# One unrolled plan of attention units in which two kinds of unit are mixed

### What is the reference?

```python
# first attention, x is (4, 1024, 128)
Q, K, V = proj(Wq, bq), proj(Wk, bk), proj(Wv, bv)      # 4 * 16 heads of 8
_, top_idx = jax.lax.top_k(jnp.linalg.norm(Q, axis=2), 204)
Q_sel = jnp.take_along_axis(Q, top_idx[:, :, None], axis=1)
attn = softmax(einsum('bud,bld->bul', Q_sel, K) * 8 ** -0.5)
out_full = zeros.at[rows, top_idx].set(einsum('bul,bld->bud', attn, V))
x = layernorm(x + (out_full @ Wo.T + bo))
# second attention, quarter e of the tokens uses m = 128 >> e features
q, k, v = (einsum('bnm,dm->bnd', layernorm(x_e) [..., :m], w[:, :m]) + b for each quarter)
attn_out = softmax(q @ k.T * 128 ** -0.5) @ v           # 8 heads of 16
x = layernorm(x + (x + attn_out[..., :m] @ o_w[:m, :m].T + o_b[:m]))
```

### Which lines change?

All segments and loops give way to one list of 96 units that every engine walks, with all wait counts worked out from it as constants. The order is: 8 first-attention units ("lead"), 12 more with the between steps of batch 0 ("second"), then the second-attention units of batches 0 and 1 with the last 12 first-attention units among them, two second units to one first, as long as these last (8 in the first mix, 4 in the second); then batches 2 and 3 of the second attention alone. The value buffers v1_all and v2_all get second copies, laid over q_tokens_all and two batches of xT, which are set by GpSimd. The copy of the guard rows moves from VectorE to ScalarE. The splitting of the second q and k in three bf16 parts moves to ScalarE (roundings) and GpSimd (differences).

```diff
-PREPARE = [(17, "v", 0), (18, "v", 1)]
-BETWEEN_1 = [(2, "at", 0), (3, "at", 1), (4, "y", 0), (5, "y", 1), (6, "norm1", 0), (9, "norm2", 0), (10, "stats2", 0), (12, "norm3", 0),
...
-    plan = [("first", 1, {"after": L1, "prepare": True}),
-            ("loop1", B - 1, {"layer": L1, "after": L1, "prepare": True}),
-            ("last1", 1, {"layer": L1, "after": L2, "between": True}),
-            ("head2", 1, {"layer": L2, "after": L2, "between": True}),
-            ("loop2", B - 2, {"layer": L2, "after": L2, "between": True, "finish": True}),
-            ("last2", 1, {"layer": L2, "finish": True}),
-            ("end", 1, {"finish": True})]
+def mixed(twos, ones):
+
+    out = []
+    for i in range(0, len(twos), 2):
+        out += twos[i:i + 2] + ones[i // 2:i // 2 + 1]
     return out
...
+ONES = [u for b in range(B) for u in attention(L1, b)]
+SECOND_UNITS = 12
+STRETCHES = [("lead", ONES[:PAIRS]),
+             ("second", ONES[PAIRS:PAIRS + SECOND_UNITS]),
+             ("mix0", mixed(attention(L2, 0), ONES[PAIRS + SECOND_UNITS:][:H2])),
+             ("mix1", mixed(attention(L2, 1), ONES[PAIRS + SECOND_UNITS:][H2:])),
+             ("third", attention(L2, 2)),
+             ("last", attention(L2, 3))]
+UNITS = [u for _, units in STRETCHES for u in units]
...
+STEPS_AT = {
+    "second": [(0, 1, "v", 0, 2), (0, 3, "v", 1, 2),
+               (2, 0, "at", 0, 0), (2, 1, "at", 1, 0), (2, 2, "y", 0, 0), (2, 3, "y", 1, 0), (3, 0, "norm1", 0, 0),
+               (3, 3, "norm2", 0, 0), (4, 0, "stats2", 0, 0), (4, 3, "norm3", 0, 0), (5, 0, "xt", 0, 0), (5, 1, "xt", 1, 0),
+               (5, 2, "q2", 0, 0), (5, 3, "q2", 1, 0), (6, 0, "k2", 0, 0), (6, 0, "q_first", 0, 0), (6, 1, "k2", 1, 0),
+               (6, 2, "k_first", 0, 0), (7, 0, "q_second", 0, 0), (7, 1, "v2", 0, 0), (7, 2, "k_second", 0, 0),
+               (7, 3, "v2", 1, 0), (9, 1, "v", 0, 3), (9, 3, "v", 1, 3)],
...
+def mixed_steps(b):
+
+    return [(1, 0, "at", 0, b), (1, 1, "at", 1, b), (2, 0, "y", 0, b), (2, 1, "y", 1, b), (3, 0, "norm1", 0, b),
+            (5, 0, "norm2", 0, b), (6, 0, "stats2", 0, b), (8, 0, "norm3", 0, b), (9, 0, "xt", 0, b), (9, 1, "xt", 1, b),
+            (10, 0, "q2", 0, b), (10, 1, "q2", 1, b), (11, 0, "q_first", 0, b), (11, 0, "k2", 0, b), (11, 1, "k2", 1, b),
+            (12, 0, "k_first", 0, b), (12, 1, "q_second", 0, b), (13, 0, "v2", 0, b), (13, 1, "k_second", 0, b),
+            (13, 1, "v2", 1, b)]
...
-        v1_all = sb("v1_all", [P, PAIRS, TT, 2, VW])
-        v2_all = sb("v2_all", [P, H2, TT, VW])
+        v1_first = sb("v1_all", [P, PAIRS, TT, 2, VW])
+        v2_first = sb("v2_all", [P, H2, TT, VW])
+        v1_all = [v1_first, q_all[:, :, :].rearrange("p b t -> p (b t)").rearrange("p (g t h d) -> p g t h d", g=PAIRS, t=TT, h=2)]
+        v2_all = [v2_first, xT_all[:, 1:3, :].rearrange("p b t -> p (b t)").rearrange("p (h t d) -> p h t d", h=H2, t=TT)]
...
+            for u in range(N):
+                if UNITS[u].layer.one and UNITS[u].no1 + 3 < len(ONES):
+                    gather_rows(UNITS[u].no1 + 3)
+                if u and UNITS[u - 1].layer.one:
+                    scatter_rows(u - 1)
+                for name, *what in POOL_STEPS.get(u, ()):
+                    todo[name](*what)
...
+            def guard_copy(u):
+                w = UNITS[u].layer.qw
+                act.wait_ge(x_mm, X_NO["guard", u] + 1)
+                act.activation(g_row[:, u % RING, 0:w], xbank_b[0:GUARD * QTS, 0:w], ACT.Copy).then_inc(x_read, 1)
...
+            for u in range(N):
+                if UNITS[u].layer.one:
+                    first_unit(u)
+                else:
+                    second_unit(u)
```

More of the change, by code:

```diff
@@ L98 @@
[L98 to L185, removed]
@@ L205, in run, with __init__ @@
[L205 to L211, removed]
-    else:
[L213 to L220, removed]
+class Unit:
+    def __init__(self, layer, b, v):
+        self.layer, self.b, self.v = layer, b, v
+        self.q0 = 0 if layer.one else v % 2 * layer.nq
+        self.no1 = b * PAIRS + v if layer.one else None
@@ new lines, in attention @@
+def attention(layer, b):
+    return [Unit(layer, b, v) for v in range(layer.units)]
+def mixed(twos, ones):
+    out = []
+    for i in range(0, len(twos), 2):
+        out += twos[i:i + 2] + ones[i // 2:i // 2 + 1]
+    return out
+ONES = [u for b in range(B) for u in attention(L1, b)]
[6 more added lines that the diff above has]
+             ("last", attention(L2, 3))]
@@ new lines @@
+UNITS = [u for _, units in STRETCHES for u in units]
+N = len(UNITS)
+START, n = {}, 0
+for stretch, units in STRETCHES:
+    START[stretch] = n
+    n += len(units)
+PLACE = {id(u): i for i, u in enumerate(UNITS)}
+UNIT_AT = {(u.layer.one, u.b, u.v): i for i, u in enumerate(UNITS)}
+ONE_AT = [PLACE[id(u)] for u in ONES]
+STEPS_AT = {
[4 rows of a table added]
+               (6, 2, "k_first", 0, 0), (7, 0, "q_second", 0, 0), (7, 1, "v2", 0, 0), (7, 2, "k_second", 0, 0),
[5 rows of a table added]
+              (8, 0, "norm5", 0, 1), (8, 1, "k_first", 0, 3), (8, 1, "q_second", 0, 3), (9, 1, "k_second", 0, 3),
+              (10, 0, "v2", 0, 3), (10, 1, "v2", 1, 3)],
+    "last": [(4, 1, "ft", 0, 2), (5, 0, "ft", 1, 2), (5, 1, "fo", 0, 2), (6, 0, "fo", 1, 2), (7, 0, "norm4", 0, 2),
+             (8, 0, "norm5", 0, 2)]}
@@ new lines, in placed @@
+def placed(table):
+    out = {}
+    for stretch, places in table.items():
+        for off, *what in places:
+            out.setdefault(START[stretch] + off, []).append(what)
+    return out
+POOL_STEPS, DMA_STEPS = placed(POOL_AT), placed(DMAS_AT)
+NORM_NO = {(what[1], what[2]): i for i, what in enumerate(
+    [what for u in sorted(POOL_STEPS) for what in POOL_STEPS[u] if what[0] == "deviations"] + [("deviations", "norm4", B - 1)])}
+LOADS = []
+for place, unit in enumerate(UNITS):
+    if unit.layer.one or unit.v % 2 == 0:
+        LOADS.append([place])
+    else:
+        LOADS[[l for l, x in enumerate(LOADS) if not UNITS[x[0]].layer.one][-1]].append(place)
@@ new lines @@
+LOAD_OF = {place: l for l, x in enumerate(LOADS) for place in x}
+KV_COUNT, CLEARED, incs, clears = [], [], [0] * RING, [0] * RING
+for l, x in enumerate(LOADS):
+    incs[l % RING] += UNITS[x[0]].layer.load_incs
+    clears[l % RING] += 16 * len(x)
+    KV_COUNT.append(incs[l % RING])
+    CLEARED.append(clears[l % RING])
+FIRST_LOADS = 3
+LOADS_AT = {}
+for l in range(FIRST_LOADS, len(LOADS)):
+    first = LOADS[l][0]
+    freed_at = LOADS[l - RING][-1] + 1 if l >= RING else 0
+    wanted_at = first - (1 if first == START["mix0"] else 0) - UNITS[first].layer.load_lead
+    LOADS_AT.setdefault(max(freed_at, wanted_at + (3 if first == START["mix0"] else 0), 0), []).append(l)
@@ new lines, in is_late @@
+def is_late(w):
+    return w < N and UNITS[w].layer.one and all(UNITS[x].layer.one for x in (w - 2, w - 1) if x >= 0)
+GATHERS = {}
+for w in ONE_AT:
+    if w >= AHEAD:
+        GATHERS.setdefault(w - 2 if is_late(w) else w - 3, []).append(w)
+POINTS = []
+for u in range(N):
+    points = [[], [], [], []]
+    if is_late(u + 1):
+        points[0].append((u + 1, QTS - 1))
+    w = u + AHEAD
+    if is_late(w):
+        for q in range(QTS - 1):
+            points[q + 1].append((w, q))
+    elif w < N:
+        for q in range(QTS):
+            points[min(q + len(points[0]), 3) if is_late(u + 1) else q].append((w, q))
+    POINTS.append(points)
@@ new lines @@
+X_USES = [("gather", 0), ("guard", 0), ("gather", 1)]
+Y_USES = [x for part in FIRST_STEPS for x in part]
+for u in range(N):
+    gathers = [("gather", w) for w in GATHERS.get(u, ())]
+    turn = [("turn", u - 1)] if u else []
+    guard = [("guard", u + 1)] if u + 1 < N else []
+    X_USES += gathers + turn + guard if UNITS[u].layer.one else guard + gathers + turn
+    for j in range(len(UNITS[u].layer.slot_kt)):
+        Y_USES += [x for x in STEPS.get((u, j), ()) if x[0] in BANK_STEPS]
+X_USES += [("turn", N - 1)]
@@ L384, in half_no @@
[L384 to L400, removed]
@@ L636, in body @@
-            def body(seg):
-                if seg.name == "first":
-                    for b in range(B):
-                        store_q1(b)
-                    store_k1(0)
-                    prepared(seg)
-                    for u in range(3):
-                        load_unit(*seg.unit(u))
-                    for b in range(1, B):
-                        store_k1(b)
-                    guard_rows(seg, 0)
-                elif seg.name == "end":
-                    store_output(seg)
-                else:
-                    units(seg)
@@ new lines, in _ @@
+            for b in range(B):
+                store_q1(b)
+            store_k1(0)
+            for l in range(FIRST_LOADS):
+                load_unit(l)
+            for b in range(1, B):
+                store_k1(b)
+            guard_rows(0)
+            for u in range(N):
+                for l in LOADS_AT.get(u, ()):
+                    sp.wait_ge(pv_mm, tile_no(u, 0) + FREE_P)
```

(154 more changed lines are left out.)

961 lines of the change are left out of this document (358 added, 603 removed), and 4 rows, old and new, of the table STEPS_AT.

### Where does the old version spend its time?

One profiled execution on the slowest core, in us unless ns is written; L12 is line 12 of the kernel. 1 busy time (PEld: TensorE's weight loads), 2 busy tenths in 40 slices (PEclk: granted clock), 3 DMA queues, 4 the chain that ended last, 5 costly groups with the idle time before them and its releaser, 6 DMA issues.

```text
span 1060.8 us, 24962 instructions
## 1 busy us (share of the span) xinstructions
PE 818.0 (77%) x8455; PEld 390.1 (37%) x8548; DVE 744.2 (70%) x1862; ACT 529.6 (50%) x1085; POOL 401.5 (38%) x355
## 2 busy tenths in 40 slices
PE   6303788788778777848879988787977888999893
PEld 4101333333333333413434444444434434444442
DVE  7996766666655766566768786767767866888771
ACT  3400344344434434524576665665655664676773
POOL 4505577777777775764006000143000160000000
PEclk9755888878877987868979998999999988999996
DMA  8610221211211131133011432114121204131200
GB/s 258 231 59 2 64 51 40 75 38 37 75 38 38 42 91 37 42 120 103 22 52 32 160 90 73 41 34 168 40 86 62 62 21 160 42 102 42 61 22 21
DMA packets 63448, 75.15 MB, mean 71 GB/s; under 512 B 14561, under 2 KB 37616, under 8 KB 63344
## 3 DMA queue, kind: packets, MB, share of 16 engines
q1 hardware_dynamic: 55152, 72.77, 21.5%
q0 software_dynamic: 8192, 1.03, 2.1%
HBM read 31.38 MB, written 29.25 MB: 57 GB/s over the span
## 4 chain that ended last, share of the span: by engine, by line
PE 38%; DVE 9%; issue 6%; POOL 6%; ACT 5%; DMA 4%; SPq 4%; ACTq 0%; DVEq 0%; POOLq 0%
PE vbank L1329 11%; PE sbank L1317 10%; PE mbank L1299 9%; DVE mx_halves L1060 4%; DMA queries<-g_row 2%; PE ybank L1241 2%; ACT probs L788 2%; POOL attention L737 2%; DMA queries<-q_parts 2%; PE xbank L1342 2%; POOL q_sel L722 2%; PE ybank L1374 1%; DVE stats L1100 1%; ACT fin_in L809 1%; SPq L511 1%
## 5 line engine op out<-in xcount | busy, mean ns | idle before, releaser
L1060 DVE TENSOR_REDUCE mx_halves<-mbank 128x1 f32<-128x512 f32 (+1 forms) x768 | 491.1, 684 | 182.8 <-PE mbank L1299 175.6
L788 ACT ACTIVATE probs<-sbank 128x512 f32<-128x512 f32 (+1 forms) x768 | 406.4, 566 | 244.5 <-PE sbank L1317 227.9
L1317 PE MATMUL sbank<-queries,keys 128*128 128x512 bf16 (+1 forms) x677 | 244.8, 398 | 62.8 <-ACT probs L788 32.1
L1329 PE MATMUL vbank<-probs,values 128*32 128x128 f32 (+1 forms) x6144 | 280.9, 289 | 6.0 <-ACT pv_sb L800 5.9
L1299 PE MATMUL mbank<-keys,queries 128*128 128x512 bf16 (+1 forms) x766 | 263.2, 425 | 20.0 <-DVE mx_halves L1060 15.0
L1329 PEld LDWEIGHTS vbank<-probs,values 128*32 128x32 f32 x6144 | 143.7, 113 | 196.2 <-issue 133.7
L722 POOL DMA_INDIRECT q_sel<-q_tokens,indices x128 | 142.5, 1113 | 71.4 <-issue 71.1
L737 POOL DMA_INDIRECT attention<-o_sel,indices x128 | 140.7, 1099 | 71.9 <-issue 36.0
L742 POOL TENSOR_TENSOR var<-mv,eps_t 128x8 f32<-128x8 f32 x12 | 2.4, 201 | 434.4 <-DVE mv L1104 434.4
L1299 PEld LDWEIGHTS mbank<-keys,queries 128*128 128x128 bf16 (+1 forms) x768 | 80.4, 116 | 116.0 <-DVE mx_halves L1060 40.2
L1317 PEld LDWEIGHTS sbank<-queries,keys 128*128 128x128 bf16 x768 | 68.4, 104 | 139.1 <-issue 67.4
(11 more groups left out here) (145 smaller groups left out, 643.7 us busy)
## 6 DMA issues: line engine op xcount, KB each, us to landing
keys<-k_parts SPq DMA_DIRECT2D x64, 192.0 KB
k_parts<-k_part SPq DMA_DIRECT2D x36, 256.0 KB, 2.8
values<-v_all SPq DMA_DIRECT2D x32, 256.0 KB
q_parts<-q_part SPq DMA_DIRECT2D x24, 256.0 KB
queries<-q_parts SPq DMA_DIRECT2D x32, 192.0 KB
values<-v_all SPq DMA_DIRECT2D x32, 128.0 KB
xT<-in_xT SPq DMA_DIRECT2D x7, 512.0 KB, 4.1
k_parts<-q_part SPq DMA_DIRECT2D x12, 256.0 KB, 3.3
```

The costliest lines, as they stand in the source:

```text
L788: act.activation(probs[:, kt % RING, 0:L.nq], sbank[kt % 2][:, 0:L.nq], ACT.Exp, scale=L.scale).then_inc(exp_done, 1)
L1060: dve.tensor_reduce(to, mbank[(2 * q + c) % M_BANKS][0:L.qw, :], AX_X, ALU.max).then_inc(max_red, 1)
L1317: pe.matmul(sbank[kt % 2][:, 0:L.nq], keys[:, s, kt * P:kt * P + P], queries[:, s, q0:q0 + L.nq], start=True, stop=True).then_inc(score_mm, 1)
L1329: ins = pe.matmul(vbank[VW * g:VW * g + VW, 0:w], values[:, s, c:c + VW], probs[:, kt % RING, g * w:g * w + w], start=(kt == 0), stop=(kt ...
```

### How fast was the old version?

| what | value |
|---|---|
| median of 3 runs | 1063.2 us |
| profiled execution | 1062.73 us, its span 1060.8 us |
| mean granted TensorE clock | 0.862 |
| TensorE matmul busy | 818.0 us (77%) |
| VectorE busy | 744.2 us (70%) |
| ScalarE busy | 529.6 us (50%) |
| GpSimd busy | 401.5 us (38%) |

### What was predicted before the run?

It took GpSimd to bound the first attention and TensorE, with VectorE close behind, the second. Moving 12 units saves 38 us and the seam 10 us: 1063 - 38 - 10 = 1015 us, range 990 to 1044 us.

### Did it help?

Faster: a run takes 3.0% less time than it did.

The kernel after took 1030.35 us (median of 4 runs, 1025.15 to 1032.11), the kernel before 1061.83 us beside it: 31.5 us less, a ratio of 0.970 with a 95% interval of 0.9648 to 0.9752.

A forecast was written before the change was run, and what follows sets the result against it.

The forecast's parts named there:

- The mechanism forecast: 12 first-attention units, held up by GpSimd, move into the second attention, where GpSimd is idle; 38 us saved.
- The saving per moved unit: 12 moved first-attention units: 11.2 us each alone, 8.0 us in the mix, so 12 x 3.2 = 38 us saved.
- The steps of batches 1 and 2: Steps in the mixes other than the seam's: their effect was counted as nothing.
- The step that failed: First attention: GpSimd's four gathers and four scatters allow a unit no less than 8 x 1.40 = 11.2 us.
- The unit's cost of 8.0 us in the mix: Mixed first-attention unit: TensorE work 8.9 us at clock 0.83, about 7.4 at full clock, 8.0 at 92% busy.
- The seam: Between first and second attention: 15 us lost before; with four first-attention units behind batch 0's steps, 10 us come back.
- the strongest case for slower: In the mixes, alternating queues make each first unit cost 12 us, seam gives nothing: 1073 us; slower given 0.07.

### Why was the prediction right and where it was wrong?

**The main cause.** The kernel is faster because 12 first-attention units stand among second-attention units. With all 32 ahead again and everything else of the change kept but the places of the steps of batches 1 and 2, the time was 1056.7 us, a ratio of 0.998 to the kernel before (0.9944 to 1.0011); with the mixing it was 1030.35 us. Of 31.5 us gained, 26.3 us are the mixing's. What the 5 us left are, by these runs, can't be told from the scatter between runs. The mechanism forecast was the right one in kind: work that GpSimd holds up was put where GpSimd has room. It is a part of the gain only, though.

**The saving per moved unit: near in size, wrong in its parts.** The prediction took 11.2 us for a unit alone, by GpSimd's 8 x 1.40 us, and 8.0 us in the mix, and forecast 38 us. Measured from the starts of the units, one adds 8.2 us in the mix and costs 11.0 us alone, or 11.5 us if the projections of values among the alone units are counted in: 34.1 or 39.7 us for twelve. That this lies near 38 is in part luck, as errors cancel. Against the kernel without mixing, whose last 12 alone units take 131.7 us, the difference is 33.0 us (that kernel's profiled execution lay 3.0 us over its median), and the unit starts split it in three:

- GpSimd's pace, 11.0 us: with one scatter in place of four in the kernel without mixing these 12 units took 120.7 us. By the medians of four kernels (with and without mixing, with four scatters and with one) GpSimd's share of the mixing's gain is 8.5 of 26.3 us.
- A unit without GpSimd's limit still takes 10.06 us alone. In a mix with no steps a group of two second units and one first takes 22.0 us, and a second unit by itself 6.4 us, which leaves 9.2 us: 12 x 0.86 = 10 us. Alone, each unit waits for its neighbour's row maxima, query rows and guard rows; between second units those are ready earlier. This part is read from the traces and not isolated: turning the query rows earlier in alone units gained nothing in the total (with one scatter, 3.0 us in the 17 units that it touches, against 4.9 us that it cost ahead of them), and neither did filling TensorE's waits with extra matmuls, although these raised the granted clock from 0.87 to 1.00 over most of the first eight units. The filling was tried with four scatters only, where GpSimd's pace lies close behind.
- The steps of batches 1 and 2, 12 us: beyond 6.4 us per unit the second attention of these batches spent 284.4 - 32 x 6.4 = 79.6 us on steps and their waits; with 12 first units among them, at 12 groups of 22.0 us and 8 units of 6.4 us, it is 383.1 - 315.2 = 67.9 us. This part too is what the account leaves over, and no run isolates it. The prediction had counted it as nothing. It had also taken GpSimd for idle in the second attention, from a stretch without steps; over batches 0 and 1 of the kernel before GpSimd was busy 51 of 285 us, which still left room.

**The step that failed: GpSimd alone sets the pace of the first attention.** The prediction had a unit there take no less than 8 x 1.40 = 11.2 us, with nothing else near. With three of four scatters left out of the kernel before, GpSimd's part of a unit fell to 7.0 us and an alone unit without steps still took 10.3 to 10.5 us. The whole fell by 19.9 us, 0.6 us per unit, and more than half of that where steps stand among the units. The floor was real over long stretches, as GpSimd's rows show, with no gap but the 0.30 us between two operations, but not for one unit: with all four scatters six lead units of the kernel after took 62.0 us, 10.3 each, as gathers run three units ahead and scatters may lag. A second limit lay under the floor by about a microsecond. The scatters' share is not small in itself: leaving three of four out gained 25.4 us in the kernel without mixing, about as much as the mixing. Mixing and fewer scatters together gained 43.1 us (1013.5 us), where the sum of each alone is 51.7: they overlap by some 8.6 us.

**The unit's cost of 8.0 us in the mix: too low by 1.2 us.** The prediction scaled TensorE's busy time with the granted clock, 8.9 x 0.83 = 7.4 us. In the steady mix a unit costs 9.2 us at a clock of 1.00. TensorE's busy time there is 59.75 us in 66 us, 19.9 us per group, of which two second units are 11.8 us (18.43 of 20 us before, times 6.4), so 8.1 us are left and not 7.4: the busy time fell by less than the clock rose. The 12 us of the steps hid this error.

**The seam: 10 us forecast as gained, 0.7 to 6.3 us lost.** The 20 units left alone took 257.4 us where 256.7 us (by 11.0 us for each unit moved) or 251.1 us (by 11.5 us) would have matched the kernel before. Two things are seen. TensorE waits 5.6 us for the first load of second-attention queries; with the 24 units after the lead all ahead of the second attention this wait is gone and the 12 units with steps take 164.6 in place of 173.7 us. And in the kernel before the gathers had ended at 447 us, 51 us ahead of the second attention, while the steps now stand among units that all need both gathers and scatters: with one scatter in place of four this stretch fell from 173.7 to 156.1 us, and with GpSimd's four large subtractions made narrow to 169.7 us, which is near the scatter. That the prediction expected four units behind the steps to be enough was wrong: the stores of q and k were issued from 324.0 and 337.9 us, in the ninth and the tenth unit of that stretch, and the queries were wanted in the eleventh, from 340.4 us.

**The range and the strongest case for slower.** A first unit at 12 us in the mix did not occur in the mean: it added 8.2 us over all twelve, and 9.2 to 9.4 us where no steps stood. The time lay 15 us above the forecast, within the range, and of the 16.5 us that are missing from the forecast gain of 48 us the seam is 10.7 (by 11.0 us per alone unit) to 16.3 us (by 11.5 us).

### What carries over to other kernels?

A stage bound by one engine's issue rate can share its time with a stage in which that engine idles, and the gain is the difference of the two paces only if no second limit is passed on the way; take the first limit away in an experiment (here: fewer scatters) before its whole distance is credited to the plan. Interleaving can also hide the stalls of short side steps; by the account of the unit starts that was a third of the gain here, 12 of 33 us, though no run isolates it. A cure for one limit has to be tried with the neighbouring limit out of the way, or that one takes the gain back within a few units. Look at the seam too: what the interleaved stage needs first must be stored well before, and the units just ahead of it are where a wait reappears.

### What did the runs show of the hardware?

The granted clock moves between two levels, 1.2 and 2.4 GHz, in short pieces. In a first-attention unit with one scatter it fell after TensorE had waited 1.55 us for query rows in an otherwise busy unit: the pair of 512-column matmuls took 1.09 us then and 0.64 us elsewhere. In the first attention alone it was 0.83 in the mean of a stretch, in the steady mix 1.00. In the kernel before with one scatter, three alone units at 1.00 throughout took 9.5 us, and twelve at 0.83 or 0.84 took 10.3 to 10.7 us. That is the pattern that the Trainium skill's page "TensorE: Matmul & The Clock Gate", section "HAM oscillation — how this bites in real kernels", describes: a wait lets the clock fall and the work behind it starts slow. There the waits are for DMAs; the trace agrees on the pattern, with a shorter wait, for VectorE. What the low clock costs is not settled. Four extra matmuls in each wait brought 1.00 in place of 0.87 and made the eight lead units 0.4 us shorter each (81.4 in place of 84.4 us), and nothing in the median of the whole; but in that kernel GpSimd had no gap, and the eighth unit waited for it.

An indirect DMA of 102 rows took GpSimd 1.08 to 1.13 us and 0.30 us passed before the next, in the kernels shown. The share of busy time hides such a floor: GpSimd was busy 15.7 of 20 us and had no more to give.
